# Layer norm by pairs, contiguous input and output, and hT kept batch by batch

### What is the reference?

```python
h = maximum(layernorm(x), 0)
# layer 0: two graph convolutions, then LSTMs over windows of p tokens
h = relu(einsum('ts,bsh->bth', adj, h @ Wg0 + bg0))
h = relu(einsum('ts,bsh->bth', adj, h @ Wg1 + bg1))
for p in 1..4:                       # zero initial state, last hidden state kept
    wins = h[:, :128//p*p].reshape(-1, p, 128)
    h[:, p-1::p] = lstm_last(Wih[p-1], Whh[p-1], bih[p-1], bhh[p-1], wins)
x = x + h
h = maximum(layernorm(x), 0)
# layer 1: graph attention
Wh = h @ W
e = leaky((Wh @ a1)[:, :, None] + (Wh @ a2)[:, None, :], 0.2)
e = where(adj == 0, -inf, e)
x = x + softmax(e) @ Wh
```

### Which lines change?

- The norm of layer 0 is computed in pairs of batches (items st, ag, va on VectorE, pw on GpSimd, sh on VectorE), and each pair is scaled by ScalarE (nm) or by VectorE (ce, sc).
- `x` lies in DRAM piece by piece, each contiguous (2, 2 and 4 batches for B, 4 and 4 for A). The output lies in DRAM as 128 tokens by all batches and features, and the host transposes it.
- The adjacency and the dense weights are two transfers, and the later ones are issued without waiting for `x`.
- bg1 is one row, added by TensorE as a product with a row of -1.
- V's eviction writes `hT` batch by batch, and W reads contiguous columns.
- ScalarE runs one Relu early; there are three warm-ups before the first product, one after it, and one after the first variance.
- The lists of items are reordered. The two new switches that would give W and PT to VectorE are empty.

```diff
-WARM_BEFORE, WARM_AFTER = 2, 2
+WARM_BEFORE, WARM_AFTER, WARM_LATE = 3, 1, 1
...
-SHARED_NORMS = [("B", 0), ("B", 1)]
+WEIGHTED_BY_VECTOR = []
+
+PROBS_BY_VECTOR = []
+
+X_PIECES = {"B": [(0, 2), (2, 4), (4, 8)], "A": [(0, 4), (4, 8)]}
...
-    "tensor": """BU.0 BU.1 BH.0 BH.1 Bbias.2 Bbias.1 BM.0 BM.1 AU.0 BR.0 AH.0 BR.1 AU.1 Bg.0 AM.0 Bo.0 AH.1
-        Bg.1 Bo.1 AR.0 AM.1 Ag.0 AR.1 Ao.0 Bg.2 Ag.1 Ao.1 Bo.2 Bx.3 Bg.3 Bq.3 Ag.2 Ao.2 Bo.3 Ax.3 Ag.3 Aq.3
+    "tensor": """Bbias.1 BU.0 BU.1 BH.0 BH.1 Bbias.2 BM.0 BM.1 AU.0 BR.0 BR.1 AH.0 Bg.0 AU.1 AM.0 Bo.0 AH.1
+        Bg.1 Bo.1 AR.0 AM.1 Ag.0 Ao.0 AR.1 Bg.2 Bo.2 Ag.1 Ao.1 Bx.3 Bg.3 Bq.3 Ag.2 Bo.3 Ao.2 Ax.3 Ag.3 Aq.3
         Bg.4 Bo.4 Ao.3 Bx.5 Bg.5 Bq.5 Bo.5 Ag.4 Ao.4 Bx.6 Ax.5 Ag.5 Aq.5 Bg.6 Bq.6 Ao.5 Bo.6 Ax.6 Ag.6 Aq.6
-        Bg.7 Bo.7 Ao.6 Bx.8 Bg.8 Bq.8 Bo.8 Ag.7 Ao.7 Bx.9 Ax.8 Bg.9 Bq.9 Bo.9 Ag.8 Aq.8 Ao.8 Bx.10 Bg.10
-        Bq.10 Bo.10 Ax.9 Ag.9 Aq.9 Ao.9 Bv.0 Bv.1 BT.0 BT.1 Ax.10 Ag.10 Aq.10 Ao.10 BV.0 BV.1 Av.0 BW.0 BW.1
-        BW.2 AT.0 AT.1 AV.0 BS.0 BS.1 Av.1 AV.1 AW.0 AW.1 AW.2 BPT.0 BPT.1 AS.0 AS.1 Bout.0 Bout.1 Bout.2
-        APT.0 APT.1 Aout.0 Aout.1 Aout.2""",
-    "scalar": """Bn.8 Bn.9 BU.0 BU.1 An.8 Bsplit.1 AU.0 An.9 BR.0 Bsplit.2 AU.1 BR.1 Bg.0 Bo.0 Bt.0 Bsplit.3
-        Bg.1 Bo.1 AR.0 Bt.1 Ag.0 AR.1 Ao.0 At.0 Bg.2 Ag.1 Ao.1 Bo.2 Bt.2 At.1 Bg.3 Bq.3 Ag.2 Ao.2 At.2 Bt.3
-        Bo.3 Ag.3 Aq.3 Bg.4 Bo.4 Bt.4 At.3 Ao.3 Bg.5 Bq.5 Bo.5 Ag.4 Ao.4 Bt.5 At.4 Bsplit.4 Ag.5 Aq.5 Bg.6
-        Bq.6 Ao.5 At.5 Bt.6 Bo.6 Ag.6 Aq.6 Bg.7 Bo.7 Bt.7 Ao.6 At.6 Bg.8 Bq.8 Bo.8 Ag.7 Bt.8 Ao.7 At.7 Bg.9
-        Bq.9 Bo.9 Ag.8 Bt.9 Aq.8 Ao.8 At.8 Bg.10 Bq.10 Bo.10 Bt.10 Ag.9 Aq.9 Ao.9 At.9 Ag.10 Aq.10 Ao.10
-        BV.0 BV.1 At.10 BW.0 BW.1 BW.2 AV.0 Bleaky.0 Bleaky.1 AV.1 AW.0 Bexp.0 Bexp.1 AW.1 AW.2 BPT.0 BPT.1
-        Aleaky.0 Aleaky.1 Aexp.0 Bout.0 Aexp.1 APT.0 APT.1""",
-    "vector": """Bbias.0 Bn.0 Bn.1 Bn.2 Bn.4 Bn.3 Bn.5 Bn.8 Bn.9 An.0 An.1 An.2 An.4 Bbias.3 BH.0 An.8 BH.1
-        An.3 Bbias.1 Bbias.2 An.5 BM.0 BM.1 Bsplit.1 An.9 AH.0 Br.0 Br.1 AM.0 Bi.0 Bsplit.2 Bw.0 AH.1 Bh.0
-        Bl.0 Bi.1 Ar.0 AM.1 Bw.1 Bh.1 Bl.1 Ai.0 Ar.1 Aw.0 Ah.0 Bi.2 Al.0 Bsplit.3 Ai.1 Bw.2 Bh.2 Bl.2 Aw.1
-        Ah.1 By.0 Al.1 Bf.3 Bi.3 Bc.3 Ai.2 Aw.2 Ah.2 Al.2 Bw.3 Bh.3 Bl.3 Af.3 Ai.3 Bi.4 Ac.3 Bw.4 Bh.4 Bl.4
-        Aw.3 Ah.3 Al.3 Bf.5 Bi.5 Bc.5 Ay.0 Ai.4 Bw.5 Aw.4 Ah.4 Al.4 Bsplit.4 Bh.5 Bl.5 Af.5 Ai.5 Bf.6 Ac.5
-        Bi.6 Bc.6 Aw.5 Ah.5 Al.5 Bw.6 Bh.6 Bl.6 Af.6 Ai.6 Bi.7 Ac.6 Bw.7 Bh.7 Bl.7 Aw.6 Ah.6 Al.6 Bi.8 Bf.8
-        Bc.8 By.1 Bw.8 Bh.8 Ai.7 Bl.8 Aw.7 Ah.7 Bbias.4 Al.7 Bf.9 Bi.9 Bc.9 Af.8 Bw.9 Bh.9 Ai.8 Bl.9 Ac.8
-        Aw.8 Ah.8 Bf.10 Al.8 Bi.10 Bc.10 Ay.1 Bw.10 Bh.10 Af.9 Ai.9 Bl.10 Ac.9 BT.0 Aw.9 Ah.9 Bm.0 Al.9 BT.1
-        Bm.1 Bm.2 Bm.4 Ai.10 Bm.3 Af.10 Ac.10 Bm.5 Aw.10 Ah.10 Al.10 AT.0 AT.1 Am.0 Am.1 Am.4 Am.2 Btop.0
-        Am.3 Btop.1 Am.5 Bsub.1 Atop.0 Atop.1 Bout.0 Asub.1 Bout.1 Bout.2 Aout.0 Aout.1 Aout.2""",
-    "pool": """Bn.6 Bn.7 An.6 An.7 Bm.6 Bm.7 Am.6 Am.7 Bout.0""",
+        Bg.7 Ao.6 Bo.7 Bx.8 Bg.8 Bq.8 Bo.8 Ag.7 Ao.7 Bx.9 Ax.8 Bg.9 Bq.9 Bo.9 Ag.8 Aq.8 Ao.8 Bx.10 Bg.10
+        Bq.10 Bo.10 Bv.0 Ax.9 Ag.9 Aq.9 BT.0 BV.0 BT.1 Ao.9 Bv.1 BV.1 Ax.10 Ag.10 Aq.10 Ao.10 BW.0 Av.0 Av.1
+        BW.1 BW.2 AT.0 AT.1 AV.0 AV.1 BS.0 BS.1 AW.0 AW.1 AW.2 BPT.0 AS.0 AS.1 BPT.1 Bout.0 Bout.1 APT.0
+        Bout.2 APT.1 Aout.0 Aout.1 Aout.2""",
...
-    "scalar": """Bn.8 Bn.9 BU.0 BU.1 An.8 Bsplit.1 AU.0 An.9 BR.0 Bsplit.2 AU.1 BR.1 Bg.0 Bo.0 Bt.0 Bsplit.3
-        Bg.1 Bo.1 AR.0 Bt.1 Ag.0 AR.1 Ao.0 At.0 Bg.2 Ag.1 Ao.1 Bo.2 Bt.2 At.1 Bg.3 Bq.3 Ag.2 Ao.2 At.2 Bt.3
-        Bo.3 Ag.3 Aq.3 Bg.4 Bo.4 Bt.4 At.3 Ao.3 Bg.5 Bq.5 Bo.5 Ag.4 Ao.4 Bt.5 At.4 Bsplit.4 Ag.5 Aq.5 Bg.6
-        Bq.6 Ao.5 At.5 Bt.6 Bo.6 Ag.6 Aq.6 Bg.7 Bo.7 Bt.7 Ao.6 At.6 Bg.8 Bq.8 Bo.8 Ag.7 Bt.8 Ao.7 At.7 Bg.9
-        Bq.9 Bo.9 Ag.8 Bt.9 Aq.8 Ao.8 At.8 Bg.10 Bq.10 Bo.10 Bt.10 Ag.9 Aq.9 Ao.9 At.9 Ag.10 Aq.10 Ao.10
-        BV.0 BV.1 At.10 BW.0 BW.1 BW.2 AV.0 Bleaky.0 Bleaky.1 AV.1 AW.0 Bexp.0 Bexp.1 AW.1 AW.2 BPT.0 BPT.1
-        Aleaky.0 Aleaky.1 Aexp.0 Bout.0 Aexp.1 APT.0 APT.1""",
-    "vector": """Bbias.0 Bn.0 Bn.1 Bn.2 Bn.4 Bn.3 Bn.5 Bn.8 Bn.9 An.0 An.1 An.2 An.4 Bbias.3 BH.0 An.8 BH.1
-        An.3 Bbias.1 Bbias.2 An.5 BM.0 BM.1 Bsplit.1 An.9 AH.0 Br.0 Br.1 AM.0 Bi.0 Bsplit.2 Bw.0 AH.1 Bh.0
-        Bl.0 Bi.1 Ar.0 AM.1 Bw.1 Bh.1 Bl.1 Ai.0 Ar.1 Aw.0 Ah.0 Bi.2 Al.0 Bsplit.3 Ai.1 Bw.2 Bh.2 Bl.2 Aw.1
-        Ah.1 By.0 Al.1 Bf.3 Bi.3 Bc.3 Ai.2 Aw.2 Ah.2 Al.2 Bw.3 Bh.3 Bl.3 Af.3 Ai.3 Bi.4 Ac.3 Bw.4 Bh.4 Bl.4
-        Aw.3 Ah.3 Al.3 Bf.5 Bi.5 Bc.5 Ay.0 Ai.4 Bw.5 Aw.4 Ah.4 Al.4 Bsplit.4 Bh.5 Bl.5 Af.5 Ai.5 Bf.6 Ac.5
-        Bi.6 Bc.6 Aw.5 Ah.5 Al.5 Bw.6 Bh.6 Bl.6 Af.6 Ai.6 Bi.7 Ac.6 Bw.7 Bh.7 Bl.7 Aw.6 Ah.6 Al.6 Bi.8 Bf.8
-        Bc.8 By.1 Bw.8 Bh.8 Ai.7 Bl.8 Aw.7 Ah.7 Bbias.4 Al.7 Bf.9 Bi.9 Bc.9 Af.8 Bw.9 Bh.9 Ai.8 Bl.9 Ac.8
-        Aw.8 Ah.8 Bf.10 Al.8 Bi.10 Bc.10 Ay.1 Bw.10 Bh.10 Af.9 Ai.9 Bl.10 Ac.9 BT.0 Aw.9 Ah.9 Bm.0 Al.9 BT.1
-        Bm.1 Bm.2 Bm.4 Ai.10 Bm.3 Af.10 Ac.10 Bm.5 Aw.10 Ah.10 Al.10 AT.0 AT.1 Am.0 Am.1 Am.4 Am.2 Btop.0
-        Am.3 Btop.1 Am.5 Bsub.1 Atop.0 Atop.1 Bout.0 Asub.1 Bout.1 Bout.2 Aout.0 Aout.1 Aout.2""",
-    "pool": """Bn.6 Bn.7 An.6 An.7 Bm.6 Bm.7 Am.6 Am.7 Bout.0""",
+        Bg.7 Ao.6 Bo.7 Bx.8 Bg.8 Bq.8 Bo.8 Ag.7 Ao.7 Bx.9 Ax.8 Bg.9 Bq.9 Bo.9 Ag.8 Aq.8 Ao.8 Bx.10 Bg.10
+        Bq.10 Bo.10 Bv.0 Ax.9 Ag.9 Aq.9 BT.0 BV.0 BT.1 Ao.9 Bv.1 BV.1 Ax.10 Ag.10 Aq.10 Ao.10 BW.0 Av.0 Av.1
+        BW.1 BW.2 AT.0 AT.1 AV.0 AV.1 BS.0 BS.1 AW.0 AW.1 AW.2 BPT.0 AS.0 AS.1 BPT.1 Bout.0 Bout.1 APT.0
+        Bout.2 APT.1 Aout.0 Aout.1 Aout.2""",
+    "scalar": """Bnm.0 Bnm.2 BU.0 BU.1 Anm.0 Anm.1 Bsplit.1 AU.0 Anm.2 BR.0 BR.1 Bsplit.2 Anm.3 Bsplit.3 AU.1
+        Bg.0 Bt.0 Bo.0 Bg.1 Bo.1 AR.0 Bt.1 Ag.0 Ao.0 AR.1 Bg.2 Bo.2 Bt.2 At.0 Ag.1 Ao.1 At.1 Bg.3 Bq.3 Ag.2
+        Ao.2 At.2 Bo.3 Bt.3 Ag.3 Aq.3 Bg.4 Bo.4 Bt.4 At.3 Ao.3 Bg.5 Bq.5 Bo.5 Ag.4 Ao.4 Bt.5 At.4 Bsplit.4
+        Ag.5 Aq.5 Bg.6 Bq.6 Ao.5 At.5 Bt.6 Bo.6 Ag.6 Aq.6 Bg.7 Bo.7 Bt.7 Ao.6 At.6 Bg.8 Bq.8 Bo.8 Ag.7 Ao.7
+        At.7 Bt.8 Bg.9 Bq.9 Bo.9 Bt.9 Ag.8 Aq.8 Ao.8 Bg.10 At.8 Bq.10 Bo.10 Bt.10 Ag.9 Aq.9 BV.0 Ao.9 At.9
+        Ag.10 Aq.10 BV.1 Ao.10 At.10 BW.0 BW.1 BW.2 AV.0 AV.1 Bleaky.0 Bleaky.1 AW.0 Bexp.0 AW.1 AW.2 BPT.0
+        Bexp.1 Aleaky.0 Aleaky.1 BPT.1 Aexp.0 Bout.0 Aexp.1 APT.0 APT.1""",
...
-    "vector": """Bbias.0 Bn.0 Bn.1 Bn.2 Bn.4 Bn.3 Bn.5 Bn.8 Bn.9 An.0 An.1 An.2 An.4 Bbias.3 BH.0 An.8 BH.1
-        An.3 Bbias.1 Bbias.2 An.5 BM.0 BM.1 Bsplit.1 An.9 AH.0 Br.0 Br.1 AM.0 Bi.0 Bsplit.2 Bw.0 AH.1 Bh.0
-        Bl.0 Bi.1 Ar.0 AM.1 Bw.1 Bh.1 Bl.1 Ai.0 Ar.1 Aw.0 Ah.0 Bi.2 Al.0 Bsplit.3 Ai.1 Bw.2 Bh.2 Bl.2 Aw.1
-        Ah.1 By.0 Al.1 Bf.3 Bi.3 Bc.3 Ai.2 Aw.2 Ah.2 Al.2 Bw.3 Bh.3 Bl.3 Af.3 Ai.3 Bi.4 Ac.3 Bw.4 Bh.4 Bl.4
-        Aw.3 Ah.3 Al.3 Bf.5 Bi.5 Bc.5 Ay.0 Ai.4 Bw.5 Aw.4 Ah.4 Al.4 Bsplit.4 Bh.5 Bl.5 Af.5 Ai.5 Bf.6 Ac.5
-        Bi.6 Bc.6 Aw.5 Ah.5 Al.5 Bw.6 Bh.6 Bl.6 Af.6 Ai.6 Bi.7 Ac.6 Bw.7 Bh.7 Bl.7 Aw.6 Ah.6 Al.6 Bi.8 Bf.8
-        Bc.8 By.1 Bw.8 Bh.8 Ai.7 Bl.8 Aw.7 Ah.7 Bbias.4 Al.7 Bf.9 Bi.9 Bc.9 Af.8 Bw.9 Bh.9 Ai.8 Bl.9 Ac.8
-        Aw.8 Ah.8 Bf.10 Al.8 Bi.10 Bc.10 Ay.1 Bw.10 Bh.10 Af.9 Ai.9 Bl.10 Ac.9 BT.0 Aw.9 Ah.9 Bm.0 Al.9 BT.1
-        Bm.1 Bm.2 Bm.4 Ai.10 Bm.3 Af.10 Ac.10 Bm.5 Aw.10 Ah.10 Al.10 AT.0 AT.1 Am.0 Am.1 Am.4 Am.2 Btop.0
-        Am.3 Btop.1 Am.5 Bsub.1 Atop.0 Atop.1 Bout.0 Asub.1 Bout.1 Bout.2 Aout.0 Aout.1 Aout.2""",
-    "pool": """Bn.6 Bn.7 An.6 An.7 Bm.6 Bm.7 Am.6 Am.7 Bout.0""",
+        Bg.7 Ao.6 Bo.7 Bx.8 Bg.8 Bq.8 Bo.8 Ag.7 Ao.7 Bx.9 Ax.8 Bg.9 Bq.9 Bo.9 Ag.8 Aq.8 Ao.8 Bx.10 Bg.10
+        Bq.10 Bo.10 Bv.0 Ax.9 Ag.9 Aq.9 BT.0 BV.0 BT.1 Ao.9 Bv.1 BV.1 Ax.10 Ag.10 Aq.10 Ao.10 BW.0 Av.0 Av.1
+        BW.1 BW.2 AT.0 AT.1 AV.0 AV.1 BS.0 BS.1 AW.0 AW.1 AW.2 BPT.0 AS.0 AS.1 BPT.1 Bout.0 Bout.1 APT.0
+        Bout.2 APT.1 Aout.0 Aout.1 Aout.2""",
+    "scalar": """Bnm.0 Bnm.2 BU.0 BU.1 Anm.0 Anm.1 Bsplit.1 AU.0 Anm.2 BR.0 BR.1 Bsplit.2 Anm.3 Bsplit.3 AU.1
+        Bg.0 Bt.0 Bo.0 Bg.1 Bo.1 AR.0 Bt.1 Ag.0 Ao.0 AR.1 Bg.2 Bo.2 Bt.2 At.0 Ag.1 Ao.1 At.1 Bg.3 Bq.3 Ag.2
+        Ao.2 At.2 Bo.3 Bt.3 Ag.3 Aq.3 Bg.4 Bo.4 Bt.4 At.3 Ao.3 Bg.5 Bq.5 Bo.5 Ag.4 Ao.4 Bt.5 At.4 Bsplit.4
+        Ag.5 Aq.5 Bg.6 Bq.6 Ao.5 At.5 Bt.6 Bo.6 Ag.6 Aq.6 Bg.7 Bo.7 Bt.7 Ao.6 At.6 Bg.8 Bq.8 Bo.8 Ag.7 Ao.7
+        At.7 Bt.8 Bg.9 Bq.9 Bo.9 Bt.9 Ag.8 Aq.8 Ao.8 Bg.10 At.8 Bq.10 Bo.10 Bt.10 Ag.9 Aq.9 BV.0 Ao.9 At.9
+        Ag.10 Aq.10 BV.1 Ao.10 At.10 BW.0 BW.1 BW.2 AV.0 AV.1 Bleaky.0 Bleaky.1 AW.0 Bexp.0 AW.1 AW.2 BPT.0
+        Bexp.1 Aleaky.0 Aleaky.1 BPT.1 Aexp.0 Bout.0 Aexp.1 APT.0 APT.1""",
+    "vector": """Bst.0 Bag.0 Bbias.0 Bva.0 Bst.1 Bag.1 Bva.1 Bst.2 Bst.3 Bag.2 Bsh.0 Bva.2 Bce.1 Bag.3 Bsh.1
+        Bva.3 Bsh.2 Bsc.1 Bce.3 Bsc.3 Ast.0 Ast.1 Ast.2 Aag.0 Aag.1 Aag.2 Ava.0 Ava.1 Ava.2 BH.0 Ash.0 BH.1
+        Bbias.3 Ash.1 Bbias.1 Ash.2 BM.0 Ast.3 Bbias.2 BM.1 Aag.3 Bsplit.1 Ava.3 Ash.3 Br.0 Bbias.4 AH.0
```

(103 more changed lines are left out.)

133 lines of the change are left out of this document (63 added, 70 removed).

### What did one profiled run look like?

How to read it: one execution, slowest core, us unless ns; L and a number is a source line. 1 busy time by engine, 2 the same in 40 slices (tenths; PEclk the granted TensorE clock), 3 DMA queues, 4 the chain that set the end, 5 groups by cost and what they waited for, 6 DMA issues and landing times.

```text
span 116.1 us, 1838 instructions; the slowest of 8 cores (114.9 to 116.1 us)
## 1 busy us (share of the span) xinstructions
PE 107.1 (92%) x636; PEld 93.3 (80%) x636; DVE 89.9 (77%) x258; ACT 78.8 (68%) x178; POOL 10.7 (9%) x19
## 2 busy tenths in 40 slices
...
GB/s 69 229 208 20 193 265 176 6 0 0 0 3 0 0 0 6 0 0 0 0 0 0 0 6 0 0 3 6 0 0 0 0 0 0 0 8 0 12 218 132
DMA packets 5337, 4.52 MB, mean 39 GB/s; under 512 B 336, under 2 KB 4816, under 8 KB 5328
## 3 DMA queue, kind: packets, MB, share of 16 engines
...
...
## 4 chain that ended last, share of the span: by engine, by line
PE 80%; ACT 11%; DVE 4%; POOL 1%; issue 1%; DVEq 0%; ACTq 0%; POOLq 0%
PE ps_a L481 6%; PE ps_a L482 6%; PE ps_a L492 6%; PE ps_b L481 5%; PE ps_b L482 5%; PE ps_b L492 5%; PE ps_b L506 4%; PE ps_b L542 3%; PE ps_b L419 3%; PE ps_b L514 3%; PE ps_a L961 3%; PE ps_a L419 3%; PE ps_b L507 3%; PE ps_a L506 3%; PE ps_a L514 3%; PE ps_a L507 3%
## 5 line engine op out<-in xcount | busy, mean ns | idle before, releaser
L618 ACT ACTIVATE gates_a<-ps_a,bias 128x256 f32<-128x256 f32 (+2 forms) x39 | 19.6, 565 | 7.7 <-PE ps_a L514 6.6
L618 ACT ACTIVATE gates_b<-ps_b,bias 128x256 f32<-128x256 f32 (+2 forms) x39 | 19.4, 564 | 5.1 <-PE ps_b L514 4.6
L481 PE MATMUL ps_b<-h_hi_b,W_hi 128*128 128x256 f32 (+2 forms) x39 | 12.9, 343 | 0.0
L481 PE MATMUL ps_a<-h_hi_a,W_hi 128*128 128x256 f32 (+2 forms) x39 | 12.6, 336 | 0.0
L482 PE MATMUL ps_a<-h_hi_a,W_lo 128*128 128x256 f32 (+2 forms) x39 | 12.4, 329 | 0.0
L482 PE MATMUL ps_b<-h_hi_b,W_lo 128*128 128x256 f32 (+2 forms) x39 | 12.3, 327 | 0.0
L896 POOL TENSOR_TENSOR rstd_b<-var_b,neg_half 128x4 f32<-128x4 f32 x4 | 4.4, 1094 | 79.4 <-DVE var_b L697 79.4
L492 PE MATMUL ps_b<-h_lo_b,W_hi 128*128 128x256 f32 (+2 forms) x39 | 9.1, 329 | 0.0
L492 PE MATMUL ps_a<-h_lo_a,W_hi 128*128 128x256 f32 (+2 forms) x39 | 9.1, 329 | 0.0
L481 PEld LDWEIGHTS ps_b<-h_hi_b,W_hi 128*128 128x128 f32 x39 | 7.4, 189 | 0.8 <-issue 0.2
L506 PE MATMUL ps_b<-t_hi_b,W_hi 128*128 128x256 f32 (+2 forms) x24 | 7.7, 328 | 0.3 <-DVE t_hi_b L807 0.3
...
## 6 DMA issues: line engine op xcount, KB each, us to landing
...
```

The costliest lines, as they stand in the source:

```text
L481: mm(ps, W_hi[:, p - 1, 0, c], x_hi, start=True, stop=False)
L618: nc.scalar.activation(S.gate[scratch(k)][:, gate, 0:w], S.ps[b.bank][:, 0:w], ACT.Tanh, bias=bias[:, c:c + 1], scale=gate_scale(p, gate)) ...
```

### What were the times without the change?

| | before |
|---|---|
| median of 3 runs | 119.71 us (118.36 to 119.81) |
| the profiled execution | 117.86 us |
| its span on the slowest core, core 2 | 116.1 us |
| spans of the 8 cores | 114.9 to 116.1 us |
| mean granted TensorE clock, core 2 / other cores | 0.985 / 0.995 to 0.999 |
| busy on core 2: TensorE, VectorE, ScalarE, GpSimd | 107.1, 89.9, 78.8, 10.7 us |

### Faster or slower?

Change in run time: -1.3%.

The kernel after took 116.63 us in the median of 4 runs (116.44 to 117.02), the kernel before 119.08 us beside it (118.36 to 119.81). The ratio is 0.9865, with a 95% interval of 0.9816 to 0.9915: faster by 1.35%, under 2%. Executions in which one die ran longer at a lower clock, or which lay over 1.5% above the kernel's fastest, are left out of every ratio and of every median over cores here, so a ratio can differ from the quotient of two medians.

A forecast was written before the change was run, and what follows sets the result against it. TensorE was taken to bound from the first adjacency product to the second layer's weighted products, then ScalarE, then the last products and store. Start +0.4, end -1.4 and output -0.3 us summed to -1.3: 118.4 us, range 116.4 to 120.2.

The forecast's parts named there:

- term for the end: From W's products to the finish: 4 us saved on W, only part reaching the end, counted as -1.4 us.
- the products of W: Near the end, hT batch by batch brings W's 16 instructions from 4.0 to about 1.9 us in each stream.
- 0.9 us of V products: Near the end, BV.0 and BV.1 now delay A's last step by 0.9 us, counted within the -1.4 us.
- ScalarE takes over the bound: Near the end, ScalarE, idle for only 1.5 and 0.8 us in these stretches, becomes the bound.
- V's scattered eviction: Near the end, its scattered write or the late norms cost 2 us or more without ScalarE idle time; then 121.0 us.
- The start: Before the first adjacency product: the third warm-up delays the column sums and variance, product at 10.5 to 10.9 us; net +0.4 us.
- half of the delay: After the late start, BR.1 ahead of AH.0 and bias products in the idle start give half back, leaving +0.4 us.
- The output's longer runs: At the last store, the output's longer contiguous runs give -0.3 us.

The follow-up runs named there:

- the first four experiments: Kernel before with hT by batch, 1.0013; kernel after without that layout, 0.9900; with two warm-ups before the column sums, 0.9850; with TensorE sorting hT, 0.9932.
- the end order alone: Kernel before with the kernel after's item lists from the end of B's last LSTM step on, hT still token by token: 0.9957 of before.

### Why was the prediction right?

It said 118.4 us from 119.71, a gain of 1.3, with a 64% chance of staying within 2%. The ratio of 0.9865 is a gain of 1.6 us on 119.08, and the time of 116.63 us lies in the range of 116.4 to 120.2, near its lower edge. That the sum came out is luck in part: its term for the end was too large, and an effect that it left out made up for that.

- **The main cause** has two parts. One is the layout: keeping hT batch by batch takes the products of W from 4.0 to 2.2 us in each stream (foretold: to 1.9), since the load of the stationary operand falls from 328 to 190 ns. Cores whose clock stays up (mean of 0.99 or more) took 115.4 us before and 114.65 after, 0.7 of the 1.6 us; with all of the change but the layout they took 115.2. The other part, about 0.9 us by difference, is that falls of TensorE's granted clock no longer make one core late: at the end because they come where they cost nothing, at the start because they are rarer, by a count of cores. The slowest core lay 1.4 us above those cores in the kernel before (116.8 us, beside the first four experiments), and 0.15 above them after (114.8).
- **How the parts depend on each other.** With the layout alone the kernel took 1.0013 times before, because on the slowest cores the granted clock then fell to 0.5 under A's output products; with the layout and 1.7 us of unread products in the idle ahead of them it took 0.9857. The change protects the end by its order: it puts TensorE's 2.42 us of idle, and the fall, at 98 to 104 us, where ScalarE bounds. With layout and end order alone the ratio was 0.991, with the end order alone 0.996, and with all but the layout 0.990. No part by itself gives the whole.
- **The clock was left out of the sum, and the end was sized too large.** This is the step that failed. The prediction put the end at -1.4 us, with 0.9 us of V products that delay A's last step already counted in it, and the output at -0.3, from products and ScalarE's idle time alone. Core 6 had no fall before its last products in either profile. There the stretch from the start of A's last tanh to the end went from 24.4 to 22.8 us; with the 0.9 us of V products set against that, the two terms together gave -0.7 us instead of -1.7, and the whole change only -0.6 (115.2 to 114.6). The slowest core went from 116.1 to 114.6, and it was slowest because of a fall: its output products took 3.6 us, against 2.23 on a neighbour. So the sum of -1.3 agrees with the measured time although it lacks this part.
- **ScalarE takes over the bound.** Right: on core 6 it is busy for all of 98 to 106 us and is alone on the chain from 97 to 108. What the prediction held only as a risk, V's scattered eviction, is real and costs 0.5 us four times. Moving the sorting to TensorE instead gave 0.9932: its V products went from 0.23 to 0.46 us each, and the cores whose clock stays up took 114.7 us as before that edit.
- **The start.** Foretold at 10.5 to 10.9 us, by the third warm-up ahead of the product that VectorE waits for; measured at 9.42 to 10.67 over the cores, 10.67 on the slowest. The mechanism was right. The spread was missed, and most cores were earlier than foretold: the warm-ups ahead of that product took 5.49 us on one core and 4.44 on another. With one warm-up moved behind that product VectorE waited for the third piece of x instead (0.22 to 1.68 us), and the ratio was 0.985 with an interval of 0.970 to 1.000, so the price of the warm-up stays open.
- **The later start was made up in the middle.** From B's first product to A's last tanh of the cell the kernel after takes 81.1 us on core 6, before 81.2, though B's four V products (0.9 us), which had come behind A's last gate products, now lie ahead of them. If they cost their full time, about 1.0 us was given back, as much as the start was late on that core (10.67 against 9.63 us), where the prediction said half of the delay.
- **The output's longer runs** were given 0.3 us. Between VectorE's last work and the end lie 2.3 us in both kernels: nothing.

What stays open: the last 0.4% between layout with end order (0.9909) and the whole change (0.9865). Their intervals overlap. The profiles point to the shorter idle at the start, with fewer falls at 10 to 14 us. So does a count over executions: of two kernels without the layout but with the new end order, the one with the old start has 22 of 72 cores below a mean clock of 0.99, and the one with the new start 9 of 80. But they ran on different chips, and no run changed the start alone. Nor did a run fill the idle before A's output products without the layout, so the share of the filling in its 0.9857 is open too.

The Trainium skill, page "TensorE: Matmul & The Clock Gate", section "Part 1: The HAM clock gate", says that TensorE's clock is at 1.2 GHz when it has been idle and at 2.4 GHz when it has been busy. By that rule the trace agrees: the granted clock is 0.50 or 1.00, or between them where a stretch holds both, and it fell behind idle in each of the two kernels.
